# Cross attention, self attention and a mixture of experts in one kernel: VectorE's and SP's steps reordered, the row statistics moved to the tile before, and GpSimd adding the key squares' two halves

## The chip, the cores and the metric

One core of one Trainium2 chip. The metric is the device time of the whole program in microseconds; smaller is better. The input is 64 sequences of 64 rows of 256 numbers (4096 rows), a context of 64 x 64 rows of 128 numbers, and the weights.

## The reference

All rows are f32. The layer norm has no weights; `rmsnorm` and `rope` are the usual ones.

```python
def xattn(text, ctx, mask, Wq, Wk, Wv, Wo):        # 16 heads of 128, 8 key heads
    q, k, v = text @ Wq, ctx @ Wk, ctx @ Wv
    return softmax(mask(q k^T / sqrt(128))) v @ Wo

def ffn(x, ...):                                   # 16 heads of 128, 4 key heads
    h = rmsnorm(x, ln1_w)
    q, k, v = rmsnorm(h @ wq, qnorm_w), rmsnorm(h @ wk, knorm_w), h @ wv
    q, k = rope(q), rope(k)
    x1 = x + softmax(causal(q k^T / sqrt(128))) v @ wo
    t = rmsnorm(x1, ln2_w)
    ...                                            # 8 experts, the best 2 of each row
    return x1 + moe

x = x + xattn(layernorm(x), ctx_1024, mask, ...)
x = x + ffn(layernorm(x), ...)
```

## The kernel before, in words

The 4096 rows are 32 tiles of 128 (two sequences each). Two tiles make a group (`GT`), two groups a pass of four steps, one step a tile. The program runs four stages one after the other: weights of the cross attention are folded, the **cross stage** (32 steps), the **self stage** (32 steps), and the experts in 8 chunks of 4 tiles. In both attention stages the first and the last pass are written out and the six between are a rolled loop on every engine (`Fori`). Each engine has its own program, and the order of its instructions is the order in which they are written; engines meet by semaphores alone, and a wait holds all that stands behind it on the engine. A product in full f32 accuracy is three products of parts: ScalarE makes a rounded high part of a result in PSUM, VectorE the low part (`low`, L1342), and TensorE takes both (`mm3`).

A step of TensorE transposes the probabilities of its tile (`transpose_probs`), projects queries of a group that comes later, multiplies probabilities and values (`prob_v`, which needs high and low part of the probabilities, `PT`), makes the scores of the next tile, and then the output product (`project_out`, which needs both parts of `U`, the result of `prob_v`).

A step of VectorE in the cross stage (`cross_step`, L1590): `PT` low, `U` low, the softmax of the next tile, in even steps the layer norm of a later group (`norm_group`), and the **tail** (`tail_sum` and `tail_norm`): it adds the output product to the residual rows and makes their layer norm, in 16 operations that wait for each other one by one (`Chain`). SP stores what the tail made (`store`) and loads rows, context and residual rows.

In the self stage the keys and rotated queries come in five banks per group (`ROT_BANKS`). For each, SP swaps the halves by four DMAs into `mask_rot` (`swap`, L405), VectorE multiplies by the cosines (`turn`), and GpSimd multiplies the swapped halves by the sines and adds (`rotate`, L1823); the swap of a bank also waits until the bank two before it is rotated. The norms of queries and keys are taken at the end: ScalarE squares the keys (`k_sq`), GpSimd adds the squares of the two banks (`add_squares`, L1855), TensorE sums over the partitions with 8 products a group (`square_sums`, L698), and VectorE's `scales` (L1403) makes from these sums `diag` and `q_factor`, and in the same run of a reciprocal square root the scaling of the next group's rows, `xn`, for which it takes their statistics first. TensorE waits for `q_factor` in the odd step (`spread_factors`), and two of its banks come free by `v_low`, the low part of `V`, which VectorE makes behind `scales`. In an even step VectorE runs turns 0 and 1, `U`, softmax, turns 2 and 3, `scales`, `v_low` and the tail's sum; in an odd step turn 4, `k_scale`, `U`, softmax sums, the tail's sum, and the next group's keys (`h_times_gram`, `read_keys`). GpSimd's even step is `add_squares`, rotations 0 to 2, the probabilities of the next tile (`normalise`), rotation 3; its odd step rotation 4 and the probabilities. SP loads the rows two groups ahead at the start of an even step.

The self stage's last steps also prepare the experts: ScalarE and VectorE split their weights (`split_experts`, `expert_lows`), VectorE takes the first chunk's statistics and root, and scales the router's weights.

Of the kernel before, what the change touches and what calls it, by code (L numbers as in the profile page):

```python
# [14 lines left out]
P = 128  # L15
# [34 lines left out]
SCALE_LINKS = 3 + RSQRT_LINKS  # L50
# [57 lines left out]
def build(nc, x, ctx_in, mask, Wq, Wk, Wv, Wo, ln1_w, ln2_w, wq, wk, wv, wo, qnorm_w, knorm_w,  # L108
# [5 lines left out]
    with ExitStack() as stack:  # L114
# [225 lines left out]
        def _(sp):  # L340
# [77 lines left out]
            def attention_pass(ph, it, last=False):  # L418
                for t in range(STEPS):
# [5 lines left out]
                    if t % GT == 0:  # L425
                        load_rows(ph, g + 2, t // GT)
                        if ph == CROSS:
                            load_ctx(g + 2, t // GT)
                            load_res(ph, g + 1, (t // GT + 1) % 2)
# [17 lines left out]
            def all_passes(ph):  # L447
                attention_pass(ph, 0)
                with sp.Fori(1, PASSES - 1) as it:
                    attention_pass(ph, it)  # L450
                attention_pass(ph, PASSES - 1, last=True)
# [47 lines left out]
            load_res(SELF, 0, 0)  # L499
            for m in range(ROTS):  # L500
                swap(0, 0, 0, m)
# [23 lines left out]
        def _(pe):  # L525
# [478 lines left out]
        def _(act):  # L1004
# [124 lines left out]
            def split_experts():  # L1129
                for name, dst, src in (("wg", W_g, q_flat[0][:, 0:2048]), ("wu", W_u, q_flat[0][:, 2048:4096])):  # L1130
                    act.wait_ge(w_in[name], 32)
                    src = src.rearrange("p (k c) -> p k c", k=KD)
                    for k in range(KD):
                        copy(dst[:, 0, k, :], src[:, k, :], scale=ln_w[:, 1, k:k + 1]).then_inc(pr["hi_e"], 1)
# [59 lines left out]
            def self_step(it, t):  # L1194
# [5 lines left out]
                if final and n == TILES - GT:  # L1200
                    split_experts()
                if final and n == TILES - 1:
                    rows_full(0, 0)
# [3 lines left out]
                u_high(ph, n, 1, t)  # L1207
                if t % 2 and is_there(next_, GROUPS):
# [6 lines left out]
                seed_scores(ph, n + 2)  # L1215
                if final and n == TILES - GT:
# [121 lines left out]
        def _(dve):  # L1338
# [64 lines left out]
            def scales(g, slot, uses, there=True):  # L1403
# [6 lines left out]
                before_ = type(g) is not int or g > 0  # L1410
                if before_:
                    dve.wait_ge(s["squares_ps"], g)

                    ins = ts(rs_v[:, 0:n], b_misc[:].rearrange("p (n c) -> p n c", c=S)[:, 0:n, 0], 0.0, RMS_EPS,
                             ALU.max, ALU.add)
                    if not there:
                        ch.link(ins)
# [4 lines left out]
                cols = slice(0 if before_ else n, n + GT if there else n)  # L1422
                rsqrt(ch, None, *(a[:, cols] for a in (rs_v, rs_t, rs_y)), cols.stop - cols.start)
# [147 lines left out]
            def k_scale(g, slot, halves=range(2)):  # L1571
# [3 lines left out]
                for r in halves:  # L1575
# [3 lines left out]
                    if r == 1:  # L1579
                        last.then_inc(s["k_scaled"], 1)  # L1580
# [9 lines left out]
            def cross_step(it, t):  # L1590
                ph, n = CROSS, it * STEPS + t
                ready, next_ = ready_and_next(it, t)
                probs_low(ph, n)
                u_low(ph, n, 0, t)
# [8 lines left out]
                tail_norm(tail_sum(ph, n, t, it), t, it)  # L1603

            def self_step(it, t):
# [6 lines left out]
                if last:  # L1612
                    expert_lows(1)
                    router_weights()
# [16 lines left out]
                if there and t % 2 == 0:  # L1631
                    turn(ready, gi, slot, range(3, 4))
                    scales(ready + 1, 1 - slot, it + 2, is_there(ready + 1, GROUPS))
                    v_low(ready, slot)
                if not last:
# [5 lines left out]
                if type(n) is int and n == TILES - GT - 1:  # L1641
                    chunk_rms(chunk_statistics(0, 0, 1))
                if type(n) is int and n == TILES - GT:
                    expert_lows(0)

            def all_steps(step):
                for t in range(STEPS):
                    step(0, t)
                with dve.Fori(1, PASSES - 1) as it:
                    for t in range(STEPS):  # L1650
                        step(it, t)
                for t in range(STEPS):
                    step(PASSES - 1, t)

            def cross_attention():
# [8 lines left out]
                all_steps(cross_step)  # L1664

            def self_attention():
                ph = SELF
                rows_low(ph, 0)
                h_times_gram(0)
# [13 lines left out]
                all_steps(self_step)  # L1683
# [18 lines left out]
            scales(0, 0, 1)  # L1702
# [103 lines left out]
        def _(pool):  # L1806
# [48 lines left out]
            def add_squares(g):  # L1855
# [57 lines left out]
            pool.wait_ge(att[SELF]["sq_added"], 2)  # L1913
# [90 lines left out]
```

## Time and profile before

| what | value |
|---|---|
| runs shown | 1813.97, 1815.9 (median), 1860.15 us |
| the profiled execution | 1819.98 us, span 1818.2 us |
| instructions | 34946 |
| busy: TensorE, VectorE, ScalarE, GpSimd | 92%, 74%, 43%, 35% of the span |
| mean granted clock of TensorE | 0.971 of full speed |

The span is the time from the first to the last instruction of the profiled execution; the rest of its time lies around that. Busy shares are means over stages with different limits. The cross stage runs from about 40 to 660 us, the self stage from about 680 to 1508, the experts to the end. A timeline merges neighbouring instructions of one kind: its start, the time from the first's start to the last's end, and the idle time before the first with what ended it.

### The profile page before, as it was taken

To read this page: it belongs to the slowest core of one execution; us is meant where nothing else is said; L and a number is where in the kernel's file an instruction comes from. 1 tells how busy PE (TensorE), PEld (TensorE's weight loads), DVE (VectorE), ACT (ScalarE), POOL (GpSimd) and SP (SyncE) were. 2 spreads that over 40 slices of the span, in tenths; PEclk is the share of its full clock that TensorE was granted. 3 is DMA by queue.
4 is the path that set the end of the run, shared out by engine and by line. 5 is a ranking of instruction groups with operands and counts; after the bars stand their busy time and mean duration, and the time that the engine had idled before them with its cause. 6 is when DMAs were issued, how large, how long until landed. Compare 5 with 4: busy or idle time off the path is not lost.

```text
span 1818.2 us, 34946 instructions
## 1 busy us (share of the span) xinstructions
PE 1678.3 (92%) x12005; PEld 1530.1 (84%) x12005; DVE 1341.4 (74%) x3002; ACT 789.1 (43%) x1636; POOL 639.7 (35%) x504
## 2 busy tenths in 40 slices
PE   6899999999999976999999999999999979999998
PEld 6888898888889766888898888888888868887887
DVE  4577777777777664777777777778877877877776
ACT  4444444444444342434444444344444444444443
POOL 0111111111111015444444444444444415655665
PEclk8999999999999887999999999999999989999999
DMA  5001001010110221111111111111111320111100
GB/s 170 16 27 39 27 26 40 26 38 26 32 34 22 77 87 41 39 47 41 45 41 46 41 40 46 39 42 38 46 46 40 77 86 27 36 52 54 35 13 24
DMA packets 102449, 80.41 MB, mean 44 GB/s; under 512 B 9696, under 2 KB 100964, under 8 KB 101860
## 3 DMA queue, kind: packets, MB, share of 16 engines
q1 hardware_dynamic: 102372, 79.42, 15.2%
q8 instruction: 43, 0.70, 0.2%
q14 instruction: 34, 0.28, 0.1%
HBM read 41.64 MB, written 16.78 MB: 32 GB/s over the span
## 4 chain that ended last, share of the span: by engine, by line
PE 67%; DVE 14%; issue 6%; DMA 4%; SPq 4%; POOL 4%; ACT 1%; DVEq 0%; POOLq 0%; ACTq 0%
PE b_proj L527 26%; PE b_out L527 16%; PE b_score L527 15%; PE b_pv L527 6%; SPq L416 3%; PE b_pv L754 2%; DMA mask_rot<-qT 2%; POOL keys L1837 2%; DVE keys L1550 1%; DMA mask_rot<-keys 1%; DVE rs_t L245 1%; DVE xn L1431 1%; DVE rs_v L1389 1%; PE b_misc L606 1%; POOL qT L1843 1%
## 5 line engine op out<-in xcount | busy, mean ns | idle before, releaser
L527 PE MATMUL b_proj<-hT,weights 128*128 128x256 f32 x3456 | 455.8, 291 | 24.4 <-DVE V L1342 23.9
L527 PEld LDWEIGHTS b_proj<-hT,weights 128*128 128x128 f32 x3456 | 438.1, 198 | 31.1 <-DVE V L1342 18.2
L527 PE MATMUL b_out<-weights,U 128*128 128x512 f32 (+1 forms) x2048 | 379.5, 343 | 4.4 <-ACT U L1006 4.4
L1820 POOL TENSOR_TENSOR prob<-prob,sm 128x512 f32<-128x512 f32 x128 | 137.5, 1094 | 651.8 <-DVE sm L1461 451.4
L527 PEld LDWEIGHTS b_out<-weights,U 128*128 128x128 f32 x2048 | 317.6, 191 | 48.3 <-ACT U L1006 5.3
L527 PE MATMUL b_score<-keys,qT 128*128 128x64 f32 (+1 forms) x2048 | 246.5, 280 | 0.0
L527 PEld LDWEIGHTS b_score<-keys,qT 128*128 128x128 f32 x2048 | 240.3, 196 | 7.1 <-issue 6.7
L1006 ACT ACTIVATE qT<-b_proj,norm_w 128x256 f32<-128x256 f32 x256 | 107.4, 471 | 208.3 <-PE b_proj L527 208.3
L1342 DVE TENSOR_TENSOR U<-b_pv,U 128x512 fp32r<-128x512 f32 x128 | 82.2, 683 | 119.2 <-ACT U L1006 119.2
L1006 ACT ACTIVATE qT<-b_proj 128x256 f32<-128x256 f32 x258 | 85.4, 383 | 190.7 <-PE b_proj L527 185.3
L1831 POOL TENSOR_TENSOR mask_rot<-mask_rot,sin_t 128x512 f32<-128x512 f32 x80 | 119.4, 1492 | 79.3 <-DMA mask_rot<-qT 57.6
L527 PEld LDWEIGHTS b_proj<-weights 128*128 128x128 f32 x768 | 99.5, 190 | 24.1 <-issue 10.3
L527 PE MATMUL b_proj<-weights 128*128 128x256 f32 x768 | 104.8, 286 | 12.5 <-DVE qT L1757 8.6
L1929 POOL TENSOR_TENSOR weights<-qT,weights 128x512 fp32r<-128x512 f32 x64 | 84.2, 1316 | 77.6 <-ACT weights L1006 77.6
L1114 ACT ACTIVATE prob<-prob,q_factor 128x512 f32<-128x512 f32 x64 | 46.4, 725 | 145.8 <-DVE prob L1447 145.8
L1843 POOL TENSOR_TENSOR qT<-qT,mask_rot 128x512 f32<-128x512 f32 x64 | 82.5, 1290 | 76.3 <-DVE qT L1554 72.7
L1757 DVE SCALAR_TENSOR_TENSOR qT<-b_proj,cos_t,qT 128x256 f32<-128x256 f32 x256 | 106.0, 476 | 3.3 <-PE b_proj L527 1.9
L1445 DVE TENSOR_REDUCE mx<-b_score 128x8 f32<-128x512 f32 x128 | 87.5, 683 | 20.5 <-PE b_score L527 16.5
L527 PE MATMUL b_pv<-PT,V 64*128 64x256 f32 (+1 forms) x576 | 64.3, 346 | 36.1 <-issue 36.1
L1940 POOL TENSOR_TENSOR qT<-qT,res 128x512 f32<-128x512 f32 x64 | 82.7, 1291 | 38.2 <-DVE qT L1771 38.2
L1771 DVE SCALAR_TENSOR_TENSOR qT<-qT,b_pv 128x512 f32<-128x512 f32 x64 | 43.9, 686 | 65.4 <-ACT res L1006 62.1
L1447 DVE TENSOR_TENSOR prob<-b_score,mx 128x512 f32<-128x512 f32 x128 | 88.5, 691 | 4.4
(176 smaller groups left out, 2706.0 us busy)
## 6 DMA issues: line engine op xcount, KB each, us to landing
mask_rot<-qT SPq DMA_DIRECT2D x256, 64.0 KB, 2.0
xin<-in_x_dram SPq DMA_DIRECT2D x16, 256.0 KB, 2.8
res<-in_x_dram SPq DMA_DIRECT2D x16, 256.0 KB, 2.8
x_scratch<-summed SPq DMA_DIRECT2D x32, 128.0 KB, 1.8
y_scratch<-ln_out SPq DMA_DIRECT2D x32, 128.0 KB, 1.9
xin<-y_scratch SPq DMA_DIRECT2D x16, 256.0 KB, 2.7
res<-y_scratch SPq DMA_DIRECT2D x16, 256.0 KB, 2.8
mask_rot<-keys SPq DMA_DIRECT2D x64, 64.0 KB, 2.0
```

The costliest lines, as they stand in the source:

```text
L416: sp.dma_start(to[a:a + HALF], v[b:b + HALF]).then_inc(s[f"swap{par}"], 16)
L527: return nc.tensor.matmul(dst, lhsT, rhs, start=start, stop=stop, skip_group_check=True)
L1006: return nc.scalar.activation(dst, src, ACT.Copy, scale=scale)
L1342: return tt(dst, src, high, ALU.subtract)
L1445: nc.vector.reduce_max(m, src, AX_X).then_inc(s["row_max"], 1)
L1447: tt(prob[:, :, b, :], src, m.unsqueeze(2).to_broadcast([P, NPAIR, S]), ALU.subtract).then_inc(s["shifted"], 1)
L1757: nc.vector.scalar_tensor_tensor(out=total[:, u, tile, :], in0=b_proj[b][:, a * D:(a + 1) * D], scalar=comb[:, u, tile, e:e + 1], in1=tota ...
L1820: tt(p, p, sm[:, t % 2, b, :].unsqueeze(2).to_broadcast([P, NPAIR, S]), ALU.mult).then_inc(s["probs"], 1)
L1831: tt(wide, wide, by_batch(sin_t[:], KPAIR * 2 * GT), ALU.mult).then_inc(s["crossed"], 1)
L1843: last = tt(v, v, sines.rearrange("p (b h c) -> p b h c", h=2, c=S), ALU.add)
L1929: tt(actT[:, slot, 1], act_f[:, slot], actT[:, slot, 0], ALU.subtract).then_inc(ex["a_lo"], 1)
L1940: tt(act_f[:, e % 2], gated[:, e % 2], gate[:, e % 2], ALU.mult).then_inc(ex["act"], 1)
```

## The change

It does seven things. (1) In the cross stage the tail of a tile moves from the end of its step into the next step, between `PT` low and `U` low. (2) In the self stage the statistics of the next rows leave `scales` and become `row_statistics`, at the end of the odd step between the softmax sums and the tail; `scales` starts at once with the sums of the squares. (3) SP loads the rows three groups ahead, at the start of the odd step, and for that SP and VectorE have the last two passes of the self stage written out, the others one. (4) At the start of the self stage turns 2 and 3 come before `k_scale`. (5) At its end the experts' splits, the first chunk's statistics, its root and the router's weights move to other places in the last three steps. (6) GpSimd adds the halves of the summed key squares as well (128x256), and its `sq_added` counts three. (7) TensorE's square sums are 6 products in place of 8.

```diff
             def square_sums(g):
...
-                pe.wait_ge(s["sq_added"], 2 * (g + 1))
+                pe.wait_ge(s["sq_added"], 3 * (g + 1))
                 for i in range(GT):
-                    for a in range(2):
-                        c = a * GTOK + i * P
-                        mm(b_misc[:, i * S:(i + 1) * S], k_sq[:, 0, c:c + P], mean_f[:, 0:S], start=a == 0, stop=a == 1)
+                    mm(b_misc[:, i * S:(i + 1) * S], k_sq[:, 0, i * P:(i + 1) * P], mean_f[:, 0:S], start=True)
...
             def add_squares(g):
                 tt(k_sq[:, 0], k_sq[:, 0], k_sq[:, 1], ALU.add).then_inc(s["sq_added"], 1)
+                pool.wait_ge(s["sq_added"], 3 * g + 1)
+                tt(k_sq[:, 0, 0:GTOK], k_sq[:, 0, 0:GTOK], k_sq[:, 0, GTOK:], ALU.add).then_inc(s["sq_added"], 1)
                 pool.wait_ge(s["h_gram"], g + 1)
-                pool.wait_ge(s["sq_added"], 2 * g + 1)
...
+            def row_statistics(g, slot, uses):
+                ch = Chain(dve, att[SELF]["scales"], g, SCALE_LINKS)
+                dve.wait_ge(att[SELF][f"x_in{slot}"], 16 * uses)
+                statistics(ch, [xin[:, slot, i, :] for i in range(GT)])
+                mean_squares(ch, GT, rs_v[:, 3 * GT:4 * GT])
...
             def scales(g, slot, there=True):
-                if there:
-                    dve.wait_ge(s[f"x_in{slot}"], 16 * uses)
-                    statistics(ch, [xin[:, slot, i, :] for i in range(GT)])
-                    mean_squares(ch, GT, rs_v[:, n:n + GT])
...
             def cross_step(it, t):
                 probs_low(ph, n)
+                if type(n) is not int or n > 0:
+                    tail(n - 1, (t - 1) % STEPS, it - (1 if t == 0 else 0))
                 u_low(ph, n, 0, t)
...
-                tail_norm(tail_sum(ph, n, t, it), t, it)
...
             def self_step(it, t):
+                if type(n) is int and n == TILES - GT:
+                    chunk_rms(first_chunk.pop())
...
+                if t % 2 and is_there(next_ + 1, GROUPS):
+                    row_statistics(next_ + 1, slot, it + 2 + t // GT)
+                if type(n) is int and n == TILES - GT - 1:
+                    first_chunk.append(chunk_statistics(0, 0, 1))
+                    router_weights()
+                if type(n) is int and n == TILES - GT:
+                    expert_lows(0)
                 if not last:
                     tail_sum(ph, n, t, it)
...
             def self_attention():
-                scales(1, 1, 1)
+                scales(1, 1)
+                turn(0, 0, 0, range(2, 3))
                 v_low(0, 0)
+                turn(0, 0, 0, range(3, 4))
                 k_scale(0, 0)
-                turn(0, 0, 0, range(2, ROTS))
+                turn(0, 0, 0, range(4, ROTS))
...
             def attention_pass(ph, it, last=False):
-                    if t % GT == 0:
+                    if t % GT == 0 and ph == CROSS:
                         load_rows(ph, g + 2, t // GT)
+                    if t % GT and ph == SELF:
+                        load_rows(ph, g + 3, (t // GT + 1) % 2)
```

Three places of the order. The first is VectorE in the cross stage, from an even step into an odd one. Before, with the layer norm `xn` of a later group, the start of the tail (`summed`, `tstat`), and its end with `PT` and `U` behind it:

```order
L1400 TENSOR_SCALAR xn<-xin,stat,rs_y 128x256 x2
L1490 TENSOR_TENSOR summed<-b_out,res 128x256
L1491 TENSOR_TENSOR summed<-b_out,summed 128x256
L1501 BN_STATS tstat<-summed 128x6
...
L1506 TENSOR_SCALAR ln_out<-summed,tstat,ts_y 128x256
L1342 TENSOR_TENSOR PT<-b_pv,PT 128x512 x2
L1342 TENSOR_TENSOR U<-b_pv,U 128x8x64 x2
```

After, at the same place:

```order
L1405 TENSOR_SCALAR xn<-xin,stat,rs_y 128x256 x2
L1347 TENSOR_TENSOR PT<-b_pv,PT 128x512 x2
L1500 TENSOR_TENSOR summed<-b_out,res 128x256
L1501 TENSOR_TENSOR summed<-b_out,summed 128x256
L1511 BN_STATS tstat<-summed 128x6
...
L1516 TENSOR_SCALAR ln_out<-summed,tstat,ts_y 128x256
L1347 TENSOR_TENSOR U<-b_pv,U 128x8x64 x2
```

`PT` has moved ahead of the whole tail, and `U` stays behind it.

The second is VectorE in a self group. Before, in the even step, from the last turn to the root; `stat` and `rs_t` are the statistics of the next rows:

```order
L1554 TENSOR_TENSOR qT<-qT,cos_t 128x4x128
L1414 TENSOR_SCALAR rs_v<-b_misc 128x6
L1378 BN_STATS stat<-xin 128x6 x2
L1382 BN_AGGR stat<-stat 128x2 x2
L1388 TENSOR_TENSOR rs_t<-stat 128x2
L1389 SCALAR_TENSOR_TENSOR rs_v<-rs_t,stat 128x2
L243 TENSOR_SCALAR rs_y<-rs_v 128x8
```

After, in the odd step, from the softmax sums to the next group's keys:

```order
L1466 TENSOR_REDUCE sm<-prob 128x8 x2
L1474 RECIPROCAL sm<-sm 128x16
L1383 BN_STATS stat<-xin 128x6 x2
L1387 BN_AGGR stat<-stat 128x2 x2
L1393 TENSOR_TENSOR rs_t<-stat 128x2
L1394 SCALAR_TENSOR_TENSOR rs_v<-rs_t,stat 128x2
L1500 TENSOR_TENSOR summed<-b_out,res 128x256
L1501 TENSOR_TENSOR summed<-b_out,summed 128x256
L1549 TENSOR_TENSOR xn<-xn,b_misc 128x512
```

The four kinds of statistics rows stand ahead of the tail's sum in the odd step, and no longer between the square sums and the root.

The third is GpSimd, where an even step of the self stage begins. Before, from the two sums of `add_squares` to the first rotation:

```order
L1860 TENSOR_TENSOR k_sq<-k_sq 128x512
L1865 TENSOR_TENSOR k_sq<-xn 128x512
L1831 TENSOR_TENSOR mask_rot<-mask_rot,sin_t 128x512
L1837 TENSOR_TENSOR keys<-keys,mask_rot 64x2x256 x2
L1831 TENSOR_TENSOR mask_rot<-mask_rot,sin_t 128x512
```

After:

```order
L1886 TENSOR_TENSOR k_sq<-k_sq 128x512
L1888 TENSOR_TENSOR k_sq<-k_sq 128x256
L1892 TENSOR_TENSOR k_sq<-xn 128x512
L1857 TENSOR_TENSOR mask_rot<-mask_rot,sin_t 128x512
L1863 TENSOR_TENSOR keys<-keys,mask_rot 64x2x256 x2
```

One sum of half the width has come in between the two.

## Rows read from the trace of the kernel before

**Rows 1.** TensorE's waits over the whole span: us in total, times, longest.
```profile
PE b_pv L527 <- issue: 36.1, 18, 5.6
PE b_proj L527 <- DVE V L1342: 23.9, 15, 5.9
PE b_misc L527 <- DVE q_factor L1428: 22.8, 15, 2.8
```

**Rows 2.** Timeline of TensorE, a cross group: start, us, instructions, [idle before <-releaser].
```profile
237.52 0.96 PE L527 MATMUL b_pv<-PT,V 64*128 64x512 f32 x6 [1.34 <-issue]
...
243.09 5.90 PE L527 MATMUL b_out<-weights,U 128*128 128x512 f32 x32
```

**Rows 3.** Timeline of VectorE, the same cross group.
```profile
232.03 0.42 DVE L1490 TENSOR_TENSOR summed<-b_out,res 128x256 f32<-128x256 f32 x1
...
236.14 1.28 DVE L1342 TENSOR_TENSOR PT<-b_pv,PT 128x512 fp32r<-128x512 f32 x2
239.12 1.29 DVE L1342 TENSOR_TENSOR U<-b_pv,U 128x512 fp32r<-128x512 f32 x2 [1.70 <-ACT U L1006]
```

**Rows 4.** Timeline of TensorE, second last tile of the cross stage.
```profile
625.64 1.65 PE L527 MATMUL b_pv<-PT,V 64*128 64x512 f32 x6 [4.54 <-issue]
```

**Rows 5.** Windows: busy by engine, granted clock (PEclk), DMA share, GB/s.
```profile
1155.11:1162.61 7.50, 7.50 (x50) 7.37 (x50) 5.44 (x8) 2.52 (x6) 1.28 (x1) 0.77 0.18 52
...
635.35:643.40 8.05, 8.05 (x35) 6.93 (x35) 3.08 (x6) 0.63 (x1) 2.05 (x2) 0.69 0.89 278
```

**Rows 6.** Timeline of TensorE, first scores of the self stage.
```profile
724.47 0.61 PE L527 MATMUL b_score<-causal_b,eye_b 128*128 128x512 bf16 x1 [8.88 <-POOL qT L1843]
```

**Rows 7.** Timeline of GpSimd, ahead of those scores.
```profile
715.63 1.58 POOL L1843 TENSOR_TENSOR qT<-qT,mask_rot 128x512 f32<-128x512 f32 x1 [11.62 <-DVE qT L1554]
```

**Rows 8.** Timeline of TensorE, a self group.
```profile
1104.51 0.71 PE L527 MATMUL b_misc<-diag,mean_f 128*128 128x128 f32 x4 [1.38 <-DVE q_factor L1428]
1106.63 6.02 PE L527 MATMUL b_proj<-hT,weights 128*128 128x256 f32 x48 [1.41 <-DVE V L1342]
```

**Rows 9.** Timeline of VectorE, the chain of that group.
```profile
1097.61 0.15 DVE L1414 TENSOR_SCALAR rs_v<-b_misc 128x6 f32<-128x6 f32 x1
...
1100.89 0.17 DVE L243 TENSOR_SCALAR rs_y<-rs_v 128x8 int32<-128x8 int32 x1
...
1103.89 0.48 DVE L1427 TENSOR_SCALAR diag<-eye_f,rs_y 128x128 f32<-128x128 f32 x2
...
1104.36 1.62 DVE L1431 TENSOR_SCALAR xn<-xin,rs_y 128x256 f32<-128x256 f32 x2
```

**Rows 10.** Timeline of GpSimd beside that chain.
```profile
1097.10 2.49 POOL L1820 TENSOR_TENSOR prob<-prob,sm 128x512 f32<-128x512 f32 x2
...
1100.92 1.30 POOL L1843 TENSOR_TENSOR qT<-qT,mask_rot 128x512 f32<-128x512 f32 x1
1104.44 1.39 POOL L1831 TENSOR_TENSOR mask_rot<-mask_rot,sin_t 128x512 f32<-128x512 f32 x1 [2.22 <-DMA mask_rot<-qT]
```

**Rows 11.** Timeline of VectorE, the last self group.
```profile
1447.87 0.48 DVE L1427 TENSOR_SCALAR diag<-eye_f,rs_y 128x128 f32<-128x128 f32 x2
```

**Rows 12.** Timeline of GpSimd, the last self group.
```profile
1445.52 1.29 POOL L1843 TENSOR_TENSOR qT<-qT,mask_rot 128x512 f32<-128x512 f32 x1
```

**Rows 13.** Timeline of TensorE, the square sums of a group.
```profile
1430.72 2.00 PE L527 MATMUL b_misc<-mean_f,k_sq 128*128 128x64 f32 x16
```

**Rows 14.** Timeline of VectorE, end of an odd self tile.
```profile
928.86 0.42 DVE L1490 TENSOR_TENSOR summed<-b_out,res 128x256 f32<-128x256 f32 x1 [2.37 <-PE b_out L527]
```

**Rows 15.** Timeline of GpSimd, first rotation of the next group.
```profile
937.48 1.79 POOL L1831 TENSOR_TENSOR mask_rot<-mask_rot,sin_t 128x512 f32<-128x512 f32 x1 [1.34 <-DMA mask_rot<-keys]
```

**Rows 16.** Timeline of TensorE, second last tile of the self stage.
```profile
1475.24 1.65 PE L527 MATMUL b_pv<-PT,V 64*128 64x256 f32 x12 [5.56 <-issue]
```

**Rows 17.** Timeline of VectorE, last two tiles of the self stage.
```profile
1473.85 1.29 DVE L1342 TENSOR_TENSOR PT<-b_pv,PT 128x512 fp32r<-128x512 f32 x2
...
1495.20 2.53 DVE L1532 TENSOR_SCALAR rt_w<-rt_raw,norm_w 128x8 f32<-128x8 f32 x2
```

More of the change, by code:

```diff
@@ L447, in all_passes @@
             def all_passes(ph):
+                written_out = 1 if ph == CROSS else 2
                 attention_pass(ph, 0)
-                with sp.Fori(1, PASSES - 1) as it:
+                with sp.Fori(1, PASSES - written_out) as it:
                     attention_pass(ph, it)
-                attention_pass(ph, PASSES - 1, last=True)
+                for it in range(PASSES - written_out, PASSES):
+                    attention_pass(ph, it, last=it == PASSES - 1)
                 if ph == SELF:
@@ L499, in _ @@
             load_res(SELF, 0, 0)
+            load_rows(SELF, 2, 0)
             for m in range(ROTS):
@@ L1127, in u_high, with split_experts @@
                          value_bank(ph, half, b, t, n)[:].rearrange("p (h c) -> p h c", h=NPAIR)).then_inc(s["u_hi"], 1)
[L1129 to L1134, printed above, removed]
+            def split_experts(a):
+                name, dst, src = (("wg", W_g, q_flat[0][:, 0:2048]), ("wu", W_u, q_flat[0][:, 2048:4096]))[a]
+                act.wait_ge(w_in[name], 32)
+                src = src.rearrange("p (k c) -> p k c", k=KD)
+                for k in range(KD):
+                    copy(dst[:, 0, k, :], src[:, k, :], scale=ln_w[:, 1, k:k + 1]).then_inc(pr["hi_e"], 1)
             def chunk_scale(c, u):
@@ L1207, in self_step @@
                 u_high(ph, n, 1, t)
+                if final and n == TILES - 1:
+                    rows_full(0, 0)
                 if t % 2 and is_there(next_, GROUPS):
@@ L1215, in self_step @@
                 seed_scores(ph, n + 2)
+                if final and n == TILES - GT - 1:
+                    split_experts(0)
                 if final and n == TILES - GT:
@@ L1410, in scales @@
                 before_ = type(g) is not int or g > 0
+                if there:
+                    ch.k = STAT_LINKS
                 if before_:
                     dve.wait_ge(s["squares_ps"], g)
[L1414 to L1417, printed above, removed]
-                if there:
-                    dve.wait_ge(s[f"x_in{slot}"], 16 * uses)
-                    statistics(ch, [xin[:, slot, i, :] for i in range(GT)])
-                    mean_squares(ch, GT, rs_v[:, n:n + GT])
-                cols = slice(0 if before_ else n, n + GT if there else n)
-                rsqrt(ch, None, *(a[:, cols] for a in (rs_v, rs_t, rs_y)), cols.stop - cols.start)
+                    ch.link(ts(rs_v[:, 0:n], b_misc[:].rearrange("p (n c) -> p n c", c=S)[:, 0:n, 0], 0.0, RMS_EPS,
+                               ALU.max, ALU.add))
+                else:
+                    ch.link(nc.vector.memset(rs_v[:, 0:n], 1.0))
+                rsqrt(ch, None, rs_v, rs_t, rs_y, n + GT if there else n)
                 r = rs_y[:].bitcast(F32)
@@ L1574, in k_scale @@
                 dve.wait_ge(s["rotated"], CLEARS + ROTS * g + 1)
-                for r in halves:
+                for r in range(2):
                     rows = slice(r * RD, (r + 1) * RD)
@@ L1640, in self_step, with all_steps @@
                         read_keys(next_, 1 - slot, j)
[L1641 to L1646, printed above, removed]
+            first_chunk = []
+            def all_steps(step, written_out):
                 for t in range(STEPS):
                     step(0, t)
-                with dve.Fori(1, PASSES - 1) as it:
+                with dve.Fori(1, PASSES - written_out) as it:
                     for t in range(STEPS):
                         step(it, t)
-                for t in range(STEPS):
-                    step(PASSES - 1, t)
+                for it in range(PASSES - written_out, PASSES):
+                    for t in range(STEPS):
+                        step(it, t)
             def cross_attention():
@@ L1663, in cross_attention @@
                 softmax_sum(ph, 0, 0)
-                all_steps(cross_step)
+                all_steps(cross_step, 1)
+                tail(TILES - 1, STEPS - 1, PASSES - 1)
             def self_attention():
```

34 lines of the change are left out of this document (18 added, 16 removed).

## The prediction

> **What bounds the kernel now.** I read the busy shares, TensorE's waits, and then, stage by stage, the timelines of the engines on both sides of each wait. TensorE is busy for 92% of the span, so only its idle 140 us can be had without taking products away. The view of its waits says where they are [rows 1]: 36.1 us in 18 places ahead of the product of probabilities and values, which the view calls "issue" because it knows no releaser, and in the self stage 22.8 and 23.9 us in 15 groups each for `q_factor` and for `V`, both VectorE's.
>
> The cross stage first. Of the 18 places 14 stand there, one in each pair of tiles, each like the one shown: TensorE idles 1.34 us until 237.52 [rows 2]. VectorE shows why [rows 3]: it begins the tail of the tile before at 232.03, ends it some 4.1 us later, and only then, at 236.14, makes the low part `PT` for which TensorE waits. VectorE then waits itself, 1.70 us, before `U`. So the tail stands in the wrong place by order, not by lack of time.
>
> The self stage second. TensorE waits 1.38 us for `q_factor`, spreads the factors, and waits 1.41 us for `V` before its 48 products [rows 8]. VectorE's chain ahead of it begins at 1097.61, has the row statistics behind it at 1100.89 (3.1 us), and reaches `xn` at 1104.36 [rows 9]. GpSimd works beside it without a break from 1097.10 until 1102.22 [rows 10]. The two touch: the two `xn` operations take 1.62 us, while GpSimd's product of 1.39 us starts 0.08 us after the first of them, and `V` can only follow. The chain is shortened only as far as GpSimd lets it.
>
> **The change, part by part.** The profiled execution took 1820.0 us, span 1818.2 and 1.8 around it; the sum is made against it. The median of the three runs shown is 1815.9, 4.1 lower, and I take that off at the end.
>
> *Cross stage.* The tail goes behind `PT` of the next tile. No instruction is added or removed. 14 waits of 1.34 us go: 18.8. What becomes late next is `U`, now queued behind the tail on VectorE, and TensorE's output products behind it. `PT` and tail together take about 5.4 us in either order. Before, `U` began at 239.12 and the output products at 243.09 [rows 2, 3]. After, with `PT` at its earliest when ScalarE's copy is there, some 1.5 us after 232.03, `U` still begins near 239.0, while TensorE comes 1.34 us sooner, to 241.75. The first half of `U` takes 1.29 us and is there at 240.3, so a reserve of 1.4 us stays. GpSimd has little to do here. I take 18; bounds 10 (half of the waits come back as waits for `U`) and 19.
>
> *End of the cross stage.* The last two tiles have no projections to fill with. TensorE idles 4.54 us before 625.64 [rows 4], and its output products soon after take 8.05 us at a mean granted clock of 0.69, so for much of it at 1.2 instead of 2.4 GHz [rows 5], against 5.90 in the middle of the stage [rows 2]. Without the tail, `PT` waits only for ScalarE's half copy and its own 1.28 us, an idle of about 2 us: 2.5 us less for each of two tiles. `U` of the last tile then waits for the tail, which takes back some 2 us, and a shorter idle may spare the slow stretch, worth 2 us or more each. I take 6; bounds 3 and 9.
>
> *Start of the self stage.* TensorE idles 8.88 us before its first scores, behind GpSimd's last rotation [rows 6], and GpSimd had itself waited 11.62 us for a `turn` that VectorE made only after the key scaling [rows 7]. The change makes two of those turns ahead of the scaling, so GpSimd and the swap DMAs run during the projections; what remains late is the key scaling and one turn, perhaps 1.5 us. I take 7.5; bounds 4 (the row statistics, moved ahead of the keys, collide with GpSimd) and 10.
>
> *The 14 full groups of the self stage.* By the rows of the chain alone, moving the statistics out would give 3.1 us a group [rows 9]. But the trace ran the chain once without them: the last group has no next rows. There the chain still queued up behind GpSimd, whose last product ended at 1446.81 [rows 12], and `diag` began 1.06 us later [rows 11]; with the statistics it began 1.67 us after GpSimd's end, 1103.89 against 1102.22 [rows 9, 10]. The gain up to there is 0.6 us, not 3.1. After it stands the collision at `xn`: GpSimd's product starts when its swapped query has come, which TensorE sets by its own order, and TensorE reaches it sooner by what the square sums lose. They lose 4 of 16 instructions of a 2.00 us piece [rows 13], 0.5 us. So `xn` comes 0.6 us sooner and its rival 0.5 us sooner, and the second `xn` is held again: `V` gains 0.5 us. If it slips through, `V` gains 1.6 us. Bounds a group: 0 (nothing but the waits change names) and 1.6; I take 0.5, nearest to the row in which the collision is seen, 14 times: 7, bounds 0 and 22.
>
> The Trainium skill, "SBUF — State Buffer", section "Who interferes with whom", states that VectorE and GpSimd share a port pair by an exclusive lock, and that the one who comes second is blocked for the whole instruction. By that rule the term is the 7 above; without it the chain would lose 3.1 us and TensorE's 2.8 us of waiting would go, 39 in all. The trace agrees with the lock: 1.62 us for two operations of which one ends with GpSimd's product.
>
> *The square sums.* The two products fewer take nothing more: they stand in the even tile, where TensorE is about to wait for `q_factor` anyway, so their 0.5 us is inside the term above and not added again. GpSimd's added sum of 128x256 is not in the trace. A product of twice its width takes 1.30 us [rows 10], so I put it between 0.6 and 1.3, and take 0.7. It lies ahead of the first rotation, where GpSimd waits 1.34 us for the swapped keys [rows 15]: hidden, with at least 0.04 us to spare. Without that cover each group would pay it in full, since the rotation feeds the swaps, the turns and `q_factor`. Behind it on GpSimd's queue are the rotations and the probabilities.
>
> *Statistics in the odd tile.* They go between the softmax sums and the tail, where VectorE waits 2.37 us for the output products [rows 14]. Their 3.1 us in the chain includes waiting for GpSimd; GpSimd's probabilities run here too. I expect up to 0.4 us past the old start of the tail; the keys behind it wait longer than that for ScalarE. Cost 0, bound 0.5 a group, inside the lower end above. The rows are loaded by SP at the start of the odd tile, behind the swaps of the even one, half a group ahead of their use: no wait. Two passes written out in place of one cost only code.
>
> *End of the self stage.* TensorE idles 5.56 us [rows 16] because `PT` comes at 1473.85, after statistics and reciprocal root of the first chunk [rows 17]. The statistics go into a wait for the tile before, the root behind `PT`: the idle falls to about 2, gain 3.5. In the last tile the 2.53 us of router weights [rows 17] leave the way of `U`: 2.5. I take 6; bounds 3 and 9 (one of the moved expert splits may delay GpSimd's probabilities).
>
> Sum: 18 + 6 + 7.5 + 7 + 6 = 44.5. 1820.0 - 44.5 - 4.1 = 1771.4, so 1771. All lower bounds together, 20, give 1796; all upper ones, 69, give 1747.
>
> **Rivals.** *A, the chain escapes GpSimd.* If the second `xn` is let in before GpSimd's product, each of 14 groups gains 1.6 and not 0.5: 15 more, 1756. For it: the margin is within 0.1 us by the rows. Against it: GpSimd's start moves the same way, by nearly as much.
>
> *B, hidden anyway.* TensorE's waits in the self groups stay, since another path through the swaps, the rotation and the queries ends just as late, and the shorter work of TensorE only lengthens them. In six of the 14 groups the 48 products already take 7.5 us, at a mean granted clock of 0.77 [rows 5], in place of 6.02 [rows 8], after the same two waits. If the eight others did too, 8 x 1.5 = 12 would go; without the 7 of the groups the time is 1790. The two products fewer then do nothing. For it: `V` is released by a chain that crosses four engines. Against it: that chain's own last part is the one cut.
>
> *C, slower.* In the cross stage the tail now stands between `PT` and `U`. If its chain of 13 small dependent operations is held by GpSimd (split of the context, probabilities), `U` is late for the output products of every tile. The reserve is 1.4 us; from there each us costs 31. Three products of 1 us in the way give 1.6 x 31 = 50 on top of the lost 18: 1839. For it: the self stage shows such holding. Against it: GpSimd's probabilities in this stage come after the softmax sums, when the tail is long over.
>
> **How the numbers follow.** Forecast 55%, A 20%, B 20%, C 5%. A measurement here tells about 2% from no change, so faster means below 1779.6. The forecast's own range, 1758 to 1782, lies below it but for its end: 0.53 of 0.55; A adds 0.20 and B 0.03, together 0.76. Within 2%: the rest of the forecast 0.02, B 0.17 and C 0.03, together 0.22. Slower: 0.02. The range runs from 1748, near all upper bounds, to 1794, past B.
>
> **What would show it.** Cross pairs without the 1.3 us idle, and `PT` ahead of the tail on VectorE; if the idle has moved to the output products with `U` as releaser, C. In a self group: statistics next to GpSimd's probabilities; `diag` about 1.1 us after GpSimd's rotation; the second `xn` held or not decides between forecast and A. GpSimd's added sum ending before the swapped keys land. TensorE's first scores following its projections within 2 us. The prediction is wrong if the self groups change by more than 1.6 us or the cross pairs by less than 0.7.

## The result, and the profile after

| what | before | after |
|---|---|---|
| runs | 1823.88 us median of 4 | 1764.41 us median of 4 (1762.85 to 1766.04) |
| ratio | | 0.9692, 95% interval 0.9625 to 0.9758: faster |
| the profiled execution | 1819.98, span 1818.2 | 1762.85, span 1761.1 |
| mean granted clock | 0.971 | 0.984 |

The ratio is made from fast runs alone, so it leaves out one run of the kernel before, of 1860.15 us. The prediction was 1771, within 1748 to 1794. Whether its steps made that number is seen by stages. A stage ends where TensorE starts the same instruction in both traces: the transposes of the first rows of the self stage, those of the first probabilities, the first and the last spreading of factors in the self groups (the one inside the start of the stage not counted), and the experts' first down product.

| stage | before, us | after, us | gain | forecast |
|---|---|---|---|---|
| cross, with its end | 679.88 | 653.25 | 26.6 | 18 + 6 |
| start of self | 56.70 | 45.11 | 11.6 | 7.5 |
| from there to the first spreading | 24.00 | 23.53 | 0.5 | 0 |
| 14 self groups | 688.98 | 682.38 | 6.6 | 7 |
| end of self | 69.46 | 61.04 | 8.4 | 6 |
| experts | 299.18 | 295.79 | 3.4 | 0 |
| sum | 1818.20 | 1761.10 | 57.1 | 44.5 |

TensorE's waits after (us in total, times, longest), beside [rows 1]:

```profile
PE b_misc L532 <- DVE q_factor L1438: 27.5, 15, 4.1
PE b_proj L532 <- DVE V L1347: 21.0, 13, 6.7
...
PE b_pv L532 <- ACT PT L1009: 4.9, 3, 1.6
```

The 36.1 us ahead of `prob_v` are gone but for 4.9. The waits of the self groups are still there; `q_factor`'s has even grown, from 22.8 to 27.5 us. The next timeline is VectorE's in a cross pair (start, us, instructions, [idle before <-releaser]):

```profile
228.04 1.29 DVE L1347 TENSOR_TENSOR PT<-b_pv,PT 128x512 fp32r<-128x512 f32 x2 [0.73 <-ACT PT L1009]
229.24 0.41 DVE L1500 TENSOR_TENSOR summed<-b_out,res 128x256 f32<-128x256 f32 x1
...
233.35 1.28 DVE L1347 TENSOR_TENSOR U<-b_pv,U 128x512 fp32r<-128x512 f32 x2
```

`PT` now waits only for ScalarE, the tail runs behind it, and `U` follows without a gap, where VectorE had waited 1.70 us [rows 3]. TensorE at the end of the cross stage, at the first scores and at the end of the self stage:

```profile
604.28 1.65 PE L532 MATMUL b_pv<-PT,V 64*128 64x512 f32 x6 [1.62 <-ACT PT L1009]
...
625.41 8.51 PE L532 MATMUL b_out<-weights,U 128*128 128x512 f32 x32 [3.66 <-issue]
...
688.45 0.39 PE L532 MATMUL b_score<-causal_b,eye_b 128*128 128x512 bf16 x1 [1.37 <-POOL qT L1869]
...
1426.93 0.98 PE L532 MATMUL b_pv<-PT,V 64*128 64x256 f32 x12 [1.62 <-ACT PT L1009]
```

The idle 4.54 [rows 4], 8.88 [rows 6] and 5.56 us [rows 16] are 1.62, 1.37 and 1.62, and TensorE does wait 3.66 us for `U` of the last cross tile, which now stands behind the tail. One self group of after, on VectorE, GpSimd and TensorE:

```profile
1057.87 0.15 DVE L1429 TENSOR_SCALAR rs_v<-b_misc 128x6 f32<-128x6 f32 x1
...
1063.54 0.48 DVE L1437 TENSOR_SCALAR diag<-eye_f,rs_y 128x128 f32<-128x128 f32 x2
...
1064.01 1.66 DVE L1441 TENSOR_SCALAR xn<-xin,rs_y 128x256 f32<-128x256 f32 x2
1065.60 1.28 DVE L1347 TENSOR_TENSOR V<-b_proj,V 128x512 fp32r<-128x512 f32 x2
...
1042.06 0.74 POOL L1888 TENSOR_TENSOR k_sq<-k_sq 128x256 f32<-128x256 f32 x1
...
1044.67 1.78 POOL L1857 TENSOR_TENSOR mask_rot<-mask_rot,sin_t 128x512 f32<-128x512 f32 x1 [0.62 <-DMA mask_rot<-keys]
...
1061.18 1.30 POOL L1869 TENSOR_TENSOR qT<-qT,mask_rot 128x512 f32<-128x512 f32 x1
1064.26 1.26 POOL L1857 TENSOR_TENSOR mask_rot<-mask_rot,sin_t 128x512 f32<-128x512 f32 x1 [1.78 <-DMA mask_rot<-qT]
...
1064.16 0.71 PE L532 MATMUL b_misc<-diag,mean_f 128*128 128x128 f32 x4 [1.24 <-DVE q_factor L1438]
1066.33 6.01 PE L532 MATMUL b_proj<-hT,weights 128*128 128x256 f32 x48 [1.46 <-DVE V L1347]
```

Read it against [rows 8 to 10]. The chain is 5.7 us from its start to `diag`, not 6.3, and `diag` begins 1.06 us after GpSimd's rotation ends, as forecast. Then the last product of GpSimd starts 0.25 us after the first `xn`, holds the second (1.66 us for two), and `V` waits behind them. It is the picture of before, moved. The period of a group is 47.89 us, against 48.46 before in groups whose 48 products take 6.0 us: 0.57, forecast 0.5.

### The profile page after: what moved, and what is told of

The parts are those of the page before. It is cut to its first block, busy times and chain, and to the rows that moved or that the text cites. A ratio compares the mean times of both kernels' runs of the same rounds, so it can differ in the third digit from the quotient of the medians.

```text
span 1761.1 us, 34761 instructions
## 1 busy us (share of the span) xinstructions
PE 1656.5 (94%) x11941; PEld 1506.7 (86%) x11941; DVE 1358.8 (77%) x3003; ACT 788.8 (45%) x1636; POOL 651.0 (37%) x520
## 4 chain that ended last, share of the span: by engine, by line
PE 65%; DVE 16%; issue 5%; POOL 4%; DMA 4%; SPq 4%; ACT 2%; DVEq 0%; POOLq 0%; ACTq 0%
PE b_proj L532 26%; PE b_out L532 15%; PE b_score L532 14%; PE b_pv L532 6%; SPq L417 4%; DVE rs_t L246 2%; POOL keys L1863 2%; DMA mask_rot<-qT 2%; DVE keys L1560 2%; PE b_pv L757 2%; DMA mask_rot<-keys 2%; DVE rs_t L247 2%; POOL qT L1869 1%; PE b_misc L611 1%; DVE xn L1441 1%
## 5 line engine op out<-in xcount | busy, mean ns | idle before, releaser
L532 PE MATMUL b_score<-keys,qT 128*128 128x64 f32 (+1 forms) x2048 | 240.5, 276 | 0.0
L532 PEld LDWEIGHTS b_score<-keys,qT 128*128 128x128 f32 x2048 | 234.2, 192 | 6.9 <-issue 6.5
L1347 DVE TENSOR_TENSOR PT<-b_pv,PT 128x512 fp32r<-128x512 f32 x128 | 82.4, 685 | 99.9 <-ACT PT L1009 99.5
L532 PEld LDWEIGHTS b_proj<-weights 128*128 128x128 f32 x768 | 99.5, 190 | 20.7 <-issue 10.4
L1117 ACT ACTIVATE prob<-prob 128x512 f32<-128x512 f32 x64 | 40.5, 632 | 135.0 <-DVE prob L1457 135.0
```

Source lines behind the costliest of these rows:

```text
L532: return nc.tensor.matmul(dst, lhsT, rhs, start=start, stop=stop, skip_group_check=True)
L1117: nc.scalar.activation(p, p, ACT.Exp, scale=scale).then_inc(s["expd"], 1)
L1347: return tt(dst, src, high, ALU.subtract)
```

## The experiments

The ratio is to the kernel before, measured beside it; "us" is the median of the runs and "span" that of the one profiled execution. "Groups" is the time from the first to the last spreading of factors in the self groups (14 periods) in that profile. The eight groups in the middle of the stage, which repeat each other, are called steady: "q, V" are TensorE's waits for `q_factor` and for `V` in such a group, "period" its length where the 48 products have the full clock (none: no such group). Full clock means that these products take 6.0 us at a mean granted clock of 1.00; in the slow groups they take 6.9 to 8.7 us at 0.65 to 0.85.

| kernel | us | ratio, 95% | span | groups | q, V | period |
|---|---|---|---|---|---|---|
| before | 1817 to 1819 | | 1818.2 | 688.98 | 1.4, 1.4 | 48.46 |
| after | 1764.41 | 0.9692 (0.9625 to 0.9758) | 1761.1 | 682.38 | 1.25, 1.45 | 47.89 |
| e1 cross tail alone | 1790.83 | 0.9855 (0.9830 to 0.9880) | 1787.5 | 688.75 | 1.4, 1.4 | 48.47 |
| e2 half sum alone | 1834.49 | 1.0093 (1.0069 to 1.0117) | 1830.3 | 701.90 | 2.8, 0.4 | 48.52 |
| e3 after, no half sum | 1739.48 | 0.9564 (0.9541 to 0.9587) | 1740.4 | 661.88 | 0.7, 0.4 | 46.87 |
| e4 after, statistics back | 1786.12 | 0.9831 (0.9805 to 0.9856) | 1783.5 | 702.91 | 2.85, 0.4 | none |
| e5 `V` before `xn` | 1744.93 | 0.9588 (0.9551 to 0.9624) | 1748.4 | 666.95 | 1.25, 0 | 46.46 |
| e6 GpSimd held back | 1758.63 | 0.9661 (0.9622 to 0.9699) | 1757.9 | 679.08 | 1.25, 0.4 | 46.87 |
| e7 sum, 8 products | 1747.51 | 0.9611 (0.9572 to 0.9651) | 1743.7 | 665.57 | 0.8, 0.4 | 46.87 |
| e8 factors before the turn | 1722.11 | 0.9465 (0.9429 to 0.9501) | 1719.6 | 640.84 | 0, 0.3 | 45.36 |
| e9 e8, no half sum | 1717.34 | 0.9454 (0.9426 to 0.9483) | 1712.1 | 635.61 | 0, 0 | 45.24 |
| e10 e8, `V` before `xn` | 1712.65 | 0.9435 (0.9408 to 0.9462) | 1706.7 | 632.57 | 0, 0 | 44.72 |
| e11 start alone | 1811.55 | 0.9965 (0.9941 to 0.9988) | 1801.8 | 688.44 | 1.4, 1.4 | 48.5 |
| e12 6 products, no sum | 1765.91 | 0.9718 (0.9684 to 0.9753) | 1772.2 | 691.76 | 1.25, 1.45 | 48.0 |

**e1, the cross tail alone.** This is the kernel before with part (1).

```diff
                 probs_low(ph, n)
+                if type(n) is not int or n > 0:
+                    tail(n - 1, (t - 1) % STEPS, it - (1 if t == 0 else 0))
                 u_low(ph, n, 0, t)
...
-                tail_norm(tail_sum(ph, n, t, it), t, it)
```

> The kernel before with part (1) alone: the tail of a cross tile goes behind PT of the next tile. Theory (the tail stood in the wrong place by order): the 14 idle times of 1.34 us go, 18.8, and the end of the cross stage gives 6 (3 to 9) more, so a span of 1793 (1790 to 1797) against 1818.2; the self stage keeps its waits of 1.4 and 1.4 us a group. Rival (the tail makes U late): TensorE's output products wait for U in every tile, span 1815 or above. Rival (the whole gain of the change stands here): span near 1765.

The first rows of the self stage are transposed at 652.59 us (after: 653.25, before: 679.88). So the gain of this stage is all of part (1), 27.3 us here, and the self groups keep their period. The span of 1787.5 is 2.5 below the theory's range: the stage gave 2.5 more than its 24.8, and the start of the self stage, not edited here, was 2.6 shorter (54.1 us against 56.7).

**e2, the half sum alone.** This is the kernel before with parts (6) and (7): the hunks of `add_squares` and `square_sums` in the diff above.

> The kernel before with parts (6) and (7) alone: GpSimd adds the halves, TensorE makes 6 products of square sums and not 8. Theory (TensorE reaches the wait for q_factor sooner and waits longer): the wait grows from 1.4 to 1.9 us a group, the period stays 48.5, span 1816 to 1821. Rival (the products were on the path): 15 x 0.5 us less, span 1810.7. Rival (GpSimd's 0.7 us are not covered): 15 x 0.7 more, span 1829.

It is slower by 0.7 to 1.2%, where the theory had no change. The span of 1830.3 is near that of the rival whose sum on GpSimd is not covered (1829), but not by its cause: in the group shown GpSimd, behind that sum, still waits 0.62 us for the swapped keys. VectorE, GpSimd and TensorE in one group:

```profile
1007.74 1.52 DVE L1425 TENSOR_SCALAR diag<-eye_f,rs_y 128x128 f32<-128x128 f32 x2
1009.25 0.60 DVE L1429 TENSOR_SCALAR xn<-xin,rs_y 128x256 f32<-128x256 f32 x2
...
1007.91 1.26 POOL L1829 TENSOR_TENSOR mask_rot<-mask_rot,sin_t 128x512 f32<-128x512 f32 x1 [1.88 <-DMA mask_rot<-qT]
...
1009.39 0.71 PE L527 MATMUL b_misc<-diag,mean_f 128*128 128x128 f32 x4 [2.79 <-DVE q_factor L1426]
1010.51 7.49 PE L527 MATMUL b_proj<-hT,weights 128*128 128x256 f32 x48 [0.40 <-DVE V L1340]
```

GpSimd's product comes sooner and now holds the second `diag` in place of the second `xn`. Both waits together are 3.2 us and not 2.8: the 0.45 us saved by two products have come back as waiting, which was the theory. But there is one wait of 2.8 us and one of 0.4 or none instead of two of 1.4, and behind them the 48 products take 6.9 to 8.3 us, not 6.0, in all but one of eight steady groups. In the windows of the 14 groups TensorE's busy time rises from 647.68 to 654.90 with 56 instructions fewer, its idle time from 41.3 to 47.0, and the mean granted clock falls from 0.98 to 0.96.

**e3, the changed kernel without the half sum.** Parts (6) and (7) taken out.

> The changed kernel without parts (6) and (7): GpSimd's second sum is out, TensorE makes 8 products again. Theory of the prediction (V moves with what TensorE loses): V comes 0.5 us later, 14 x 0.5 = 7 more, span 1768. Rival (the collision decides): in the changed kernel GpSimd's last product starts 0.25 us after the first xn; when TensorE projects the last queries 0.5 us later, it starts after the second xn, xn takes 0.6 us and not 1.6, V comes 1.1 us sooner, and 9 to 14 groups gain 1.0 each, span 1747 to 1752. Rival (hidden anyway): the wait for q_factor falls from 1.25 to 0.75 us and nothing else changes, span 1761.

The collision decides: 1739.48, 25 us less than the changed kernel by the medians and 20.7 by the spans.

```profile
1056.92 0.61 DVE L1443 TENSOR_SCALAR xn<-xin,rs_y 128x256 f32<-128x256 f32 x2
...
1057.72 1.28 POOL L1859 TENSOR_TENSOR mask_rot<-mask_rot,sin_t 128x512 f32<-128x512 f32 x1 [2.33 <-DMA mask_rot<-qT]
...
1057.07 0.71 PE L532 MATMUL b_misc<-diag,mean_f 128*128 128x128 f32 x4 [0.68 <-DVE q_factor L1440]
1058.18 6.01 PE L532 MATMUL b_proj<-hT,weights 128*128 128x256 f32 x48 [0.41 <-DVE V L1349]
```

GpSimd's product starts 0.2 us after the second `xn` has ended, and the two take 0.61 us; `V` comes 1.1 us sooner, and all but one of the groups have the full clock. The span of 1740.4 is below that rival's 1747 to 1752, which counted 1.0 us a group. The eight steady groups do gain 1.0 each, 8.2 of the 20.5 us; the rest lies in the groups ahead of and behind them, where the wait for `q_factor` falls from 4.0 and 3.9 us to 1.2.

**e4, the statistics back in the chain.** The changed kernel with part (2) undone: `scales` as before, the calls of `row_statistics` out.

> The changed kernel with part (2) undone: the statistics of the next rows stand between the square sums and the root again; the rows are still loaded early. Theory (the chain queues behind GpSimd either way): 0.6 us a group more, 14 groups 8, span 1769; if the longer waits bring the slow clock back into the 48 products of six groups, 9 more, 1778. Rival (the statistics cost what their rows say): 3.1 us a group more, span 1804. Rival (another path ends as late): no change, 1761.

The span is 1783.5, nearer the theory with its clock clause (1778) than the 3.1 us a group (1804). TensorE's idle time in the groups rises from 42.4 to 48.3, which is 0.42 a group against the 0.6 expected; its busy time rises by 14.6 with the same instructions, where 9 were expected: again `diag` is the one held (1.49 us), the wait for `q_factor` is 2.85, and none of eight steady groups keeps the full clock.

**e7 and e12, which half of the half sum.** e7 makes GpSimd's sum into a place that is written again right behind it, with 8 products; e12 has 6 products and no sum, so half of the keys' square sums is left out.

```diff
-tt(k_sq[:, 0, 0:GTOK], k_sq[:, 0, 0:GTOK], k_sq[:, 0, GTOK:], ALU.add)
+tt(k_sq[:, 1, 0:GTOK], k_sq[:, 0, 0:GTOK], k_sq[:, 0, GTOK:], ALU.add)
```

> The changed kernel, where GpSimd makes its second sum into a place that is written again right behind, and TensorE makes 8 products. Theory (TensorE, 0.5 us earlier by the two products, brings GpSimd's last product onto the chain): without the two products less the loss goes, waits 0.7 and 0.4 us, span 1740 to 1744 as without both. Rival (GpSimd's 0.7 us are the loss): span 1758 to 1763.

> The changed kernel without GpSimd's second sum, but with TensorE's 6 products: half of the keys' square sums is left out. Theory (TensorE's two products less alone bring GpSimd's last product onto the chain): span 1757 to 1763 as the changed kernel, waits 1.25 and 1.45 us. Rival (GpSimd's sum is a part of it): 1744 to 1755.

The waits of both are as the theory has them: with the sum but 8 products they are 0.8 and 0.4, near those without either; with 6 products alone they are the changed kernel's. So TensorE's two products fewer are the loss; GpSimd's 0.74 us make at most 3.7 of the 20.5 us (665.57 against 661.88). The profiled execution of e12 is the slowest of its four, and its span lies 9 us above the expected range, with the slow clock in four of the eight steady groups; its median of 1765.91 is the changed kernel's.

**e5 and e6, the meeting taken apart in two other ways.** e5 puts `v_low` ahead of `xn`; e6 lets GpSimd wait before its odd step's rotation.

```diff
+                        if is_there(ready + 1, GROUPS):
+                            pool.wait_ge(att[SELF]["norm_rows"], ready + 2)
                         rotate(ready, gi, slot, range(4, ROTS))
```

> The changed kernel with V low ahead of xn on VectorE. Theory (V waits only for xn, which GpSimd's product holds; V reads PSUM and isn't held): the wait for V falls from 1.45 to 0.4 us, the wait for q_factor stays 1.25; 9 to 14 groups gain 1.0, span 1747 to 1752. Rival (V is held by GpSimd as xn was): no change, 1761. Rival (xn behind V makes the next rows late): a new wait for the transposes of the rows, 1761 or above.

> The changed kernel, and GpSimd's last rotation of a group waits until xn of the next group is made. Theory (all of the loss is this one product of 1.3 us meeting the chain): xn takes 0.6 us, the wait for V falls to 0.4, for q_factor stays 1.25 in the steady groups and falls from 4.0 to 2.8 in the three others; span 1740 to 1750. Rival (the late rotation makes the queries late): a new wait at the scores, 1765 or above. Rival (the number of products decides, not the meeting): 1761.

e5 is as expected in span, 1748.4, and the wait for `V` is gone altogether.

```profile
1060.64 1.28 DVE L1347 TENSOR_TENSOR V<-b_proj,V 128x512 fp32r<-128x512 f32 x2
...
1060.87 1.28 POOL L1863 TENSOR_TENSOR mask_rot<-mask_rot,sin_t 128x512 f32<-128x512 f32 x1 [1.76 <-DMA mask_rot<-qT]
...
1060.79 0.71 PE L532 MATMUL b_misc<-diag,mean_f 128*128 128x128 f32 x4 [1.25 <-DVE q_factor L1438]
1061.38 6.00 PE L532 MATMUL b_proj<-hT,weights 128*128 128x256 f32 x48
```

`V`, with one operand in PSUM, takes 1.28 us beside GpSimd's product, as it does alone. The Trainium skill, "SBUF — State Buffer", section "Who interferes with whom", says that a VectorE instruction with at most one SBUF input, outside the two-port modes, does not contend with GpSimd; this row agrees.

e6 missed. The waits of its steady groups are what was expected, 1.25 and 0.41, and `xn` takes 0.61 us, but the span is 1757.9 and not 1740 to 1750:

```profile
1063.61 0.71 PE L532 MATMUL b_misc<-diag,mean_f 128*128 128x128 f32 x4 [1.26 <-DVE q_factor L1438]
1064.72 7.51 PE L532 MATMUL b_proj<-hT,weights 128*128 128x256 f32 x48 [0.41 <-DVE V L1347]
```

Of eight steady groups five take 48.4 us and three 46.9: the slow clock is back, after less waiting than in the changed kernel's steady groups, which keep the full clock. In the first pass the wait for `q_factor` falls to 3.0 and 3.3 us only.

**e8, e9, e10, the chain moved ahead of the wait that starts it.** In the changed kernel VectorE waits for a swap before turn 3 and only then starts the chain, though TensorE has made the square sums some 9 us earlier.

```diff
                 if there and t % 2 == 0:
-                    turn(ready, gi, slot, range(3, 4))
                     scales(ready + 1, 1 - slot, is_there(ready + 1, GROUPS))
                     v_low(ready, slot)
+                    turn(ready, gi, slot, range(3, 4))
```

> The changed kernel with the root, the factors, xn and V ahead of the even step's last turn on VectorE, which waits for a swap by DMA. Theory (the chain starts 1.5 us earlier, and GpSimd's last product, behind that turn, no longer meets it): q_factor is there before TensorE asks, both waits go, 2.7 us a group, span 1720 to 1735. Rival (GpSimd's probabilities and rotation 3 hold the chain as long as before): waits 1.25 and 0.4, 1747. Rival (the late turn makes rotation 3 and the scores late): 1761 or above.

> The kernel with the factors ahead of the last turn, span 1719.6, without parts (6) and (7). Theory (there TensorE hardly waits, so the two products less stand on the path): 15 x 0.45 = 7 more, span 1724 to 1728. Rival (the half sum hurts here too): 1700 to 1715. Rival (hidden): 1718 to 1721.

> The kernel with the factors ahead of the last turn, span 1719.6, and V low ahead of xn as well. Theory: the waits for V of 0.28 to 0.41 us go, 13 of them, 4 less, span 1714 to 1717. Rival (xn, half a microsecond later, now meets GpSimd's product and makes the last turn late): 1720 or above.

e8 is as expected, 1722.11:

```profile
1046.42 0.61 PE L532 MATMUL b_misc<-diag,mean_f 128*128 128x128 f32 x4
1047.34 6.01 PE L532 MATMUL b_proj<-hT,weights 128*128 128x256 f32 x48 [0.30 <-DVE V L1347]
```

e9 takes the two products' saving away there and isn't slower: the intervals of 0.9454 and 0.9465 overlap. So the theory, 7 us more, failed: in e8 `V` still comes late, the 48 products start 0.9 us after the spreading does, and in e9 0.45, so that the saving of 0.45 went into that wait. With `V` ahead of `xn` as well (e10) TensorE has no wait left in a steady group:

```profile
1038.46 0.61 PE L532 MATMUL b_misc<-diag,mean_f 128*128 128x128 f32 x4
1038.83 6.01 PE L532 MATMUL b_proj<-hT,weights 128*128 128x256 f32 x48
```

The gain was expected at 4 us and is more, 8.3 in the groups (632.57 against 640.84). Its period is 44.72 against e9's 45.24: 0.52 less, about the two products. e10 has the lowest median here, 5.4 to 5.9% below before; its interval overlaps e9's.

**e11, the start of the self stage alone.** This is the kernel before with part (4).

> The kernel before with part (4) alone: turns 2 and 3 ahead of the key scaling at the start of the self stage. Theory of the prediction: 7.5 (4 to 10) less, span 1810.7. By the whole change's traces, where this stretch lost 11.6: 1806.6, if part (4) alone makes it. Rival (another path ends as late): 1818.

The stretch takes 45.66 us, 11.0 less, so part (4) makes nearly all of the change's 11.6. The whole kernel gained 0.1 to 0.6% (2 to 11 us), the median 7.0. The profiled execution gained 16.4, of which 3.5 lie in the cross stage, which wasn't edited.

Parts (3) and (5) had no run of their own. The end of the self stage takes 68.3 to 69.9 us in the traces of before, e1, e2 and e11, and 57.1 to 61.1 in all that have both parts, also without (6) and (7) (e3) or without (2) (e4). So its gain stands with (3) and (5); which of the two it is rests on the timelines alone.

## Why the prediction came out, point by point

*The sum.* The terms made 44.5 us, the stages gave 57.1. The 12.6 too few are 2.6 in the cross stage, 4.1 at the start of the self stage, 2.4 at its end, 3.4 in the experts, and 0.1 in the rest. The 4.1 taken off because the profiled execution of before was slower than the median made up for a third of that; it did not belong to the change, and the median after is 1.6 above its own profiled execution. So the number is nearer than its terms, by luck.

*Cross stage and its end* (18 and 6): right in mechanism and, within its bounds, in size. The 14 waits went, `U` was not late (rival C fell), and TensorE's wait for `U` in the last tile came. The end gave some 8, since the shorter idle also spared slow clock: from `prob_v` of the second last tile to the end of its output products it takes 12.4 us at a mean granted clock of 0.88, before 17.8 at 0.59.

*Start of the self stage* (7.5, bounds 4 and 10): the idle fell as forecast, 8.88 to 1.37. The term was under-sized because only the idle was counted. After it the 32 products of the first scores took 5.75 us before and 3.9 after, at a mean granted clock of 0.62 and 1.00, and the 24 products before it 5.46 and 4.84. The gain of 11 lies outside the bounds.

*The 14 groups* (7, measured 6.6): the number came out, and the step "The two products fewer take nothing more" did not. The prediction said that `xn` comes 0.6 us sooner and its rival 0.5 sooner, and that the second `xn` is held again; the trace shows that, and the 0.57 of a steady group. It didn't follow that up: GpSimd's product came 0.5 us sooner by TensorE's saving. Without that saving the groups gain 27.1 us against before and not 6.6 (e3); it takes 20.5 back (682.38 against 661.88). Rival A was thus the case of parts (1) to (5) alone, and its price of 1.6 a group is e3's: 48.46 to 46.87. Parts (6) and (7) are a loss by themselves too (e2). That the 14 groups sum to 6.6 is in part luck: the eight steady ones gave 9.1, of which 4.5 because three of them left the slow clock, and the six others gave 2.5 back.

*Statistics in the chain are worth 0.6, not 3.1*: right as to waiting (0.42 by e4). What the term left out is the clock: where GpSimd's product falls on `diag`, one long wait takes the place of two and the 48 products run slow, 14.6 us more in e4.

*GpSimd's added sum* was put at 0.7 and hidden: 0.74, and the wait for the swapped keys is still 0.62 us behind it.

*Rival B's slow clock* is there in four groups ahead of the last, behind waits of 1.65 to 4.01 us; before in six, behind 2.8 to 3.2. It gave little: TensorE's busy time in the groups falls from 647.68 to 639.99, 7.7 us, of which 14 x 0.45 = 6.3 are the products taken out. Its idle time hardly moves, 41.3 and 42.4.

*End of the self stage* (6): 8.4, inside its bounds. The idle of 5.56 and 2.79 us fell to 1.62 and 0.75; a wait of 1.72 for the probabilities is new, where GpSimd makes them in 3.92 us beside a moved expert split on VectorE (2.05 us before), a loss that the prediction's lower bound had named.

*The experts*, whose own steps the diff doesn't touch, gave 3.4 that no step had.

## What to carry to other kernels

Taking work off an engine that waits anyway can cost time: it moves everything that the engine feeds to an earlier moment, and here brought a 1.3 us product of GpSimd onto two 0.3 us operations on the path. Measure each part of a bundle alone; the gains of five parts hid two that gave 20 to 25 us back. When two engines meet on a chain, look first for a place in which the chain doesn't stand behind the other's work at all (e8), or put the operation that isn't held first (e5).

## What the runs showed of the hardware that had not been expected

- The length of a wait does not tell whether the slow clock follows. Of eight steady groups the full clock stayed in all eight with waits of 1.25 and 1.45 us (after), in four with the same waits (e12), in three with 1.25 and 0.4 (e6), in five with 1.4 and 1.4 (before), in one or none with 2.8 and 0.4 (e2, e4), in all with 0.7 and 0.4 (e3). What decides is open, and with it 0.9 to 2.7 us in each slow group.
- The first pass through the rolled loop is slower: its two groups take 51.4 us after, steady ones 47.9 (before 50.3 and 49.9, against 48.46). VectorE's turn 2 waits there for its swap, 1.50 us against 0.17 later, and the chain from the square sums to `diag` takes 6.7 us against 5.7, since GpSimd's last product falls on its small operations (817.71 us, where an operation of 0.17 us takes 1.20):

```profile
809.46 0.69 DVE L1564 TENSOR_TENSOR qT<-qT,cos_t 128x512 f32<-128x512 f32 x1 [1.50 <-DMA mask_rot<-qT]
...
1054.17 0.69 DVE L1564 TENSOR_TENSOR qT<-qT,cos_t 128x512 f32<-128x512 f32 x1 [0.17 <-DMA mask_rot<-qT]
```

In the first of these 1.8 us pass on SP from that bank's third transfer to its fourth, against 0.65 in the second, and two transfers of instructions run in that stretch; in the second none. That the one causes the other was not tried.
- The experts take 299.0 to 299.2 us in the traces of before, e1, e2 and e11, and 295.7 to 296.1 in all that come from the changed kernel. The 3.4 us lie in one chunk (16.97 us against 13.59 between the same two products), beside transfers of instructions, which the other trace doesn't have there. What causes it is open.
